# A state-space layer on one core: slots of two pairs instead of one

**Profile.** How to read it: one execution, slowest core, us unless ns; L and a number is a source line. 1 busy time by engine, 2 the same in 40 slices (tenths; PEclk the granted TensorE clock), 3 DMA queues, 4 the chain that set the end, 5 groups by cost and what they waited for, 6 DMA issues and landing times.

```text
span 3380.9 us, 58506 instructions
## 1 busy us (share of the span) xinstructions
PE 3290.5 (97%) x19408; PEld 2690.6 (80%) x19408; DVE 2391.2 (71%) x4134; ACT 2615.3 (77%) x5073; POOL 1815.4 (54%) x1613
## 2 busy tenths in 40 slices
PE   7999999989999999999999999999999999999996
PEld 6888888878887888887887788887888878888884
DVE  6667777767677766776677776777666777666666
ACT  7999999879776767777777777777778777777772
POOL 4777778766544545444445444454444544544453
PEclk8999999999999999999999999999999999999998
DMA  7777777767755556655665555665556655666660
GB/s 241 264 267 271 269 273 274 245 218 252 231 201 180 188 188 195 208 189 181 201 203 190 186 176 194 204 198 186 191 193 203 194 183 181 188 199 202 199 201 28
DMA packets 240167, 696.32 MB, mean 206 GB/s; under 512 B 29952, under 2 KB 67072, under 8 KB 239744
## 3 DMA queue, kind: packets, MB, share of 16 engines
q1 hardware_dynamic: 239872, 692.60, 61.9%
HBM read 577.13 MB, written 115.34 MB: 205 GB/s over the span
## 4 chain that ended last, share of the span: by engine, by line
PE 89%; DVE 7%; issue 2%; ACT 1%; POOL 1%; DMA 0%; DVEq 0%; POOLq 0%; SPq 0%; ACTq 0%
PE pA L585 42%; PE pO L655 20%; PE pY L610 7%; PE pW L621 5%; PE pW L634 4%; PE pW L596 4%; PE pA L756 1%; PE pY L679 1%; DVE conv L1125 1%; PE pW L669 1%; DVE wf L1362 1%; DVE prev L1148 1%; PE pO L756 0%; ACT S L908 0%; DVE acc L1266 0%
## 5 line engine op out<-in xcount | busy, mean ns | idle before, releaser
L585 PE MATMUL pA<-xT,Wc 128*128 128x512 f32 x6876 | 1732.2, 401 | 6.1 <-DVE xT L1238 3.8
L585 PEld LDWEIGHTS pA<-xT,Wc 128*128 128x128 f32 x6876 | 1255.5, 189 | 257.5 <-issue 3.9
L655 PE MATMUL pO<-Wo,gT 128*128 128x512 f32 x3072 | 785.1, 405 | 4.5 <-issue 4.2
L1125 DVE SCALAR_TENSOR_TENSOR conv<-pA,par,conv 128x511 f32<-128x511 f32 x954 | 711.4, 746 | 43.8 <-ACT conv L867 21.2
L655 PEld LDWEIGHTS pO<-Wo,gT 128*128 128x128 f32 x3072 | 572.0, 191 | 136.5 <-issue 16.3
L1549 POOL TENSOR_TENSOR y<-y,yi 128x384 f32<-128x384 f32 x256 | 266.2, 1040 | 730.8 <-DVE yi L1191 730.8
L908 ACT ACTIVATE S<-S,tok 128x128 f32<-128x128 f32 x2048 | 627.7, 389 | 8.3
L1534 POOL TENSOR_TENSOR xw<-xdt,tok 128x384 f32<-128x384 f32 x256 | 215.9, 843 | 499.0 <-DVE xdt L1173 499.0
L892 ACT ACTIVATE sgate<-pA 128x512 f32<-128x512 f32 x255 | 151.2, 593 | 412.7 <-POOL y L1554 406.8
L1160 DVE TENSOR_TENSOR S<-S,Gm 128x1024 f32<-128x1024 f32 x256 | 449.4, 1756 | 5.4 <-ACT S L915 5.4
L1558 POOL TENSOR_TENSOR gT<-y,gT 128x512 fp32r<-128x512 f32 x256 | 374.0, 1461 | 106.2 <-ACT gT L947 99.3
(11 more groups left out here) (185 smaller groups left out, 3630.4 us busy)
## 6 DMA issues: line engine op xcount, KB each, us to landing
Wc<-scratch_wc SPq DMA_DIRECT2D x432, 512.0 KB, 5.9
S<-scratch_cum SPq DMA_DIRECT2D x256, 512.0 KB, 4.5
Wo<-scratch_wo SPq DMA_DIRECT2D x192, 512.0 KB, 4.2
scratch_wc<-Wc SPq DMA_DIRECT2D x144, 512.0 KB, 4.9
EC<-scratch_ec SPq DMA_DIRECT2D x512, 96.0 KB, 2.9
scratch_wo<-Wo SPq DMA_DIRECT2D x64, 512.0 KB, 4.7
raw<-in_wc SPq DMA_DIRECT2D x73, 256.0 KB, 4.4
base<-in_wc SPq DMA_DIRECT2D x71, 256.0 KB, 4.2
```

Of the source, the lines that this page charges most:

```text
L585: mm = pe.matmul(bank_of[n][:, :], Wc[:, w % NW, wl, k, :], xT[:, (u // GROUPS) % 2, xl, k, :], start=(m == 0), stop=(m == 3 * KT - 1))
L655: mm = pe.matmul(pO[c][:, :], gT[:, gl, c * P:(c + 1) * P], Wo[:, q % NO, wl, :], start=(p == 0 and m == 0), stop=(p == XC - 1 and m == 2))
L1125: ins = dve.scalar_tensor_tensor(out=conv[:, t % 2, s:], in0=bank_of[n][:, 0:SEQ - s], scalar=tap_of(kind, q, TAPS - 1 - s), in1=conv[:, t ...
```

**Starting point.**

| | us |
|---|---|
| median of 3 runs | 3382.87 (3378.97 to 3383.38) |
| the profiled execution's own time | 3383.83 |
| its span in the trace | 3380.9 |
| TensorE matmul, busy | 3290.5 (97%) |
| TensorE weight load, busy | 2690.6 (80%) |
| ScalarE, busy | 2615.3 (77%) |
| of that, two groups of 255 table loads | 327.2 each |
| VectorE, busy | 2391.2 (71%) |
| GpSimd, busy | 1815.4 (54%) |
| TensorE in the chain that ended last | 89% of the span |

**Task.**

```python
x = x + layernorm(mamba2(layernorm(x)))        # x: 4 x 512 x 512, float32
x = x + layernorm(ffn(layernorm(x)))           # top 2 of 8 LoRA experts over one base product

def mamba2(x):                                 # 128 heads of 64, state 128, 8 groups
    gate, xBC, dt = split(x @ in_proj_w.T)
    xBC = silu(causal_conv(xBC, taps=4) + conv_b)
    hs, B, C = split(xBC)
    dt = softplus(dt + dt_bias); dA = dt * -exp(A_log)
    cum = cumsum(dA)                           # inside a chunk
    y_intra = ((C @ B.T) * exp(cum_i - cum_j) * dt_j, lower triangle) @ hs
    states  = B.T @ (hs * dt * exp(cum_last - cum))
    prev    = scan over chunks: s = exp(cum_last) * s + states
    y = y_intra + (C * exp(cum)) @ prev + D * hs
    g = groupwise_rmsnorm(y * silu(gate)) * norm_w
    return g @ out_w.T
```

**Patch.** A slot now handles two pairs, a and b = a + 1. Even pairs use bank pY and odd pairs bank pW for everything except the product with the carried states, which stays in pW; xw, prev and EC have two buffers. Both in-chunk products stand one behind the other, and the order of work on each engine is written anew. The softplus of the next batch has its reciprocal cut in halves, one half slot apart. The head of the program has a new order too, and it does the first two pairs' transposes and states before the first slot.

```diff
-SOFT = 9
+SOFT = 10
-        xw = sb("xw", [P, (CH - 1) * P])
-        prev = sb("prev", [P, CH - 1, P])
+        xw = sb("xw", [P, 2, (CH - 1) * P])
+        prev = sb("prev", [P, 2, CH - 1, P])
-        EC = sb("EC", [P, (CH - 1) * P])
+        EC = sb("EC", [P, 2, (CH - 1) * P])
-        SLOTS = range(NPAIR + 1)
+        SLOTS = range(NPAIR // 2)
+        def state_bank(q):
+            return pW if q % 2 else pY
...
             place(k + 2, b, "soft_2")
-            place(k + 3, b, "soft_3")
+            place(k + 3, b, "soft_r")
+            place(k + 4, b, "soft_s")
+            place(k + 5, b, "soft_3")
...
# the items of the ring, in order
+        for m in SLOTS:
+            a, b = 2 * m, 2 * m + 1
+            if is_pair(a + 2):
+                add_item(("x", a + 2))
+                add_item(("x", b + 2))
+                add_item(("g", a + 2))
+            add_third(a)
+            if is_pair(a + 2):
+                add_item(("g", b + 2))
+            add_third(b)
...
# TensorE
                 def turn(q):
                     pe.wait_ge(silued, conv_at["x", q] + 1)
-                    if q > 0:
-                        pe.wait_ge(state_ok, q)
+                    if q % XC == 0:
+                        pe.wait_ge(gm_ok, q // XC + 1)
+                    elif q > 1:
+                        pe.wait_ge(yi_ok if q % 2 else y_ok, q - 1)
...
-                for k in SLOTS:
-                    if k > 0 and is_pair(k + 2):
-                        project("x", k + 2)
-                    if is_pair(k):
-                        within(k)
-                    if is_pair(k + 1):
-                        turn(k + 1)
-                    ...
-                    if is_pair(k - 1):
-                        output(k - 1)
-                    if k < NPAIR - 2:
-                        across(k)
-                    if is_pair(k + 2):
-                        project("g", k + 2)
-                    if is_pair(k + 1):
-                        carry(k + 1)
+                for m in SLOTS:
+                    a, b = 2 * m, 2 * m + 1
+                    u, p = divmod(a, XC)
+                    if 0 < m < NPAIR // 2 - 1:
+                        project("x", a + 2)
+                    if a > 0 and p == 0:
+                        sum_squares(u - 1)
+                    if a > 0:
+                        output(a - 1)
+                    within(a)
+                    within(b)
+                    if is_pair(b + 2):
+                        project("x", b + 2)
+                    across(a)
+                    if p == XC - 2 and u + 1 < UNITS:
+                        score(u + 1)
+                    if is_pair(a + 2):
+                        project("g", a + 2)
+                        turn(a + 2)
+                    across(b)
+                    third(a)
+                    if is_pair(b + 2):
+                        project("g", b + 2)
+                        turn(b + 2)
+                    if p == XC - 2 and u + 1 < UNITS:
+                        turn_b(u + 1)
+                    output(a)
+                    third(b)
+                    if is_pair(a + 2):
+                        carry(a + 2)
+                        carry(b + 2)
...
# ScalarE
+                for m in SLOTS:
+                    ...
+                    if more:
+                        decay_lag(a + 2)
+                        decay(a + 2)
+                        first_tap("x", a + 2)
+                        first_tap("x", b + 2)
+                        silu("x", a + 2)
+                        decay_lag(b + 2)
+                    hi(a)
+                    if more:
+                        silu_gate(a + 2)
+                        silu("x", b + 2)
+                    third_exp(a)
+                    third(a)
+                    if more:
+                        silu_gate(b + 2)
+                    square(a)
+                    hi(b)
+                    square(b)
+                    if extra_of(a):
+                        silu(*extra_of(a))
+                    third_exp(b)
+                    if more:
+                        decay(b + 2)
+                    third(b)
...
# VectorE
+                def soft_r(b, part):
+                    cols = slice(part * SEQ // 2, (part + 1) * SEQ // 2)
+                    dve.reciprocal(vb[:, cols], vb[:, cols]).then_inc(soft, 1)
+                    if part == 1:
+                        dve.tensor_mul(vb, vb, e).then_inc(soft, 1)
...
+                for m in SLOTS:
+                    a, b = 2 * m, 2 * m + 1
+                    more = is_pair(a + 2)
+                    scores(b)
+                    skip(a)
+                    skip(b)
+                    if more:
+                        convolve("x", a + 2)
+                    inherit(a)
+                    if more:
+                        convolve("x", b + 2)
+                        scale_x(a + 2)
+                    inherit(b)
+                    if more:
+                        scale_x(b + 2)
+                        scores(a + 2)
+                    third(a)
+                    third(b)
+                    if more:
+                        advance(a + 2)
+                        advance(b + 2)
...
# GpSimd
+                for m in SLOTS:
+                    ...
+                    sum_y(a)
+                    gate(a)
+                    lo(a)
+                    if more:
+                        weigh_x(a + 2)
+                    sum_y(b)
+                    gate(b)
+                    if more:
+                        weigh_x(b + 2)
+                        sum_squares(a)
+                    lo(b)
+                    if more:
+                        sum_squares(b)
+                    third(a)
+                    third(b)
```

More of the change, by code:

```diff
@@ L185, in place @@
             for step in steps:
-                assert k not in at[step] and k in SLOTS
+                assert k not in at[step] and 0 <= k < NPAIR
                 at[step][k] = n
@@ L209, in layer @@
                 n = CH * b + t
[L210 to L213, removed]
+                k = open_slot(BS * (b - 1) + 32 + 4 * t)
+                place(k - 5, n, "x_load")
+                place(k - 4, n, "x_stats")
+                place(k - 2, n, "x_norm")
                 place(k, n, "pt")
-                k = open_slot(k + 1)
+                if b > 1:
+                    assert {m: i for i, m in at["f_out"].items()}[n - 2 * CH] < k - 5
+                k = open_slot(k + 2)
                 place(k, n, "pd")
@@ L280, in layer @@
         f_at = {}
-        for k in SLOTS:
+        for k in range(NPAIR):
             for which, step in ((2, "ff"), (1, "add_1"), (0, "f_stats")):
@@ L306, in layer, with split_soon, split_late, add_raw @@
         FIRST = [w_at[key] for key in (("b", 0), ("c", 0), ("x", 0), ("g", 0), ("x", 1), ("g", 1))]
[L307 to L324, removed]
+        soon, late = {}, {}
+        for m in range(-1, NPAIR // 2):
+            a, b = 2 * m + 2, 2 * m + 3
+            keys = [("x", a + 2), ("x", b + 2), ("g", a + 2)] if is_pair(a + 2) else []
+            soon[m] = [w_at[key] for key in keys]
+            keys = [extra_of(a)] if extra_of(a) else []
+            keys += [("g", b + 2)] if is_pair(b + 2) else []
+            late[m] = [w_at[key] for key in keys]
+            assert not extra_of(b)
+        def split_soon(m):
+            return [n for n in soon[m] if is_split(*w_by[n])]
+        def split_late(m):
+            return [n for n in late[m] if is_split(*w_by[n])]
+        raw_at, raw_slot = {}, {}
+        def add_raw(m, key):
+            raw_slot[len(raw_at)] = m
+            raw_at[key] = len(raw_at)
+        for n in FIRST + soon[-1] + late[-1]:
+            add_raw(-1, ("t", n))
+        add_raw(-1, ("o", 0))
+        for m in SLOTS:
+            for n in split_soon(m):
+                add_raw(m, ("t", n))
+            for q in (2 * m + 1, 2 * m + 2):
+                if q < BS:
+                    add_raw(m, ("o", q))
+            for n in split_late(m):
+                add_raw(m, ("t", n))
         raw_by = {n: key for key, n in raw_at.items()}
@@ L500, in _, with third @@
                 for n in range(NRAW, len(raw_at)):
-                    if raw_slot[n] < 0:
+                    if raw_slot[n] < 1:
                         load_raw(n)
-                for n in brought[-2]:
+                for n in soon[-1]:
                     store_wc(n)
[L505 to L525, removed]
-                    if is_pair(k + 1):
-                        load_ec(k + 1)
+                def third(k):
+                    if k - 1 in at["store_cum"]:
+                        store_cum(at["store_cum"][k - 1])
+                        store_ec(at["store_cum"][k - 1])
                     if k in at["x_load"]:
@@ L533, in _ @@
                         store_out(at["f_out"][k])
-                    if NPAIR - 8 <= k < NPAIR - 4:
-                        load_fx(LAST + k - (NPAIR - 8))
+                for m in SLOTS:
```

(220 more changed lines are left out.)

199 lines of the change are left out of this document (79 added, 120 removed).

**After the run.** Change in run time: +5.7%.

The changed kernel takes 3574.7 us (median of 4 runs, 3572.8 to 3577.74) against 3382.83 us before (4 runs): a ratio of 1.0571, 95% interval 1.0552 to 1.0589. It is 192 us slower. The forecast was 3347 us.

The account below looks back on a forecast made before the run. The prediction took TensorE, 97% busy, to bound the kernel, with only idle time and lost clock to win: 3383 - 44 (30 of waits, 14 of clock) + 8 for new waits = 3347 us, 3315 to 3385 in 8 of 10 cases.

Parts of the forecast that it names:

- What bounds the kernel: TensorE, busy for 97% of the span; its matmuls stay as they are, so only idle time and lost clock can be won.
- The gain: On TensorE: 30 of 34 us of transposes' waits for VectorE's state chain and 14 us of clock, 44 us in all.
- 14 us of clock: Lost clock won back, of an estimated 15 us around three softplus stages of the next batch.
- the softplus steps: VectorE's reciprocal of 3.35 us halved over two half slots; the 5.1 us wait for GpSimd's sum gets half slots of slack.
- the 8 us that it gave back for new waits: Cost on TensorE of x, x, gate sharing the ring of two banks: 8 us added to the time.
- The strongest way to the other side: Second gate projection 0.6 us late for second x convolution's bank in 128 slots: 77 us, 3416 us; slower had chance 0.13.

**Why the prediction was wrong.**

It forecast 3347 us, faster by 36 us; the kernel took 3574.7 us against 3382.8, slower by 192.

**What bounds the kernel.** That TensorE's order of work bounds it, and that only idle time and clock could change, was right: the same 19408 matmul instructions run, and 148 us more idle and about 38 us more lost clock make 186 of the 190 us between the spans.

**The gain.** The forecast took 44 us as won: 30 of the 34 us in which the transposes waited for VectorE's state chain on a shared bank, and 14 us of clock. Those waits are indeed gone from the changed kernel. The clock was not won: its mean fell from 0.989 to 0.979. And the softplus steps made a new wait: the product with the triangular mask that makes the cumulative sums of the next batch waits 17.8 us for VectorE's last softplus step, which now stands ahead of it in the same slot of two pairs. With these sums one half slot later the changed kernel took 3559.2 us, 15 us less. With the softplus spread alone, on the kernel with slots of one pair, the time was 3361.0 us against 3381.0: 20 us faster.

**The step that failed** is the 8 us that it gave back for new waits, "since x, x, gate now share the ring of two banks". To meet the measured time, with the 44 us left as won, it would have had to be about 236 us. The ring is the two banks pA0 and pA1, which all projections and the side work of a slot take in turn. The prediction checked one meeting in it, the second gate projection against the second x convolution, for a slot that holds nothing else. That meeting cost little: in the changed kernel a gate projection waited for an x convolution 17 times, 6.4 us in all. It did not lay out the slots that also hold a B or C projection or side work. In those, the ring's order is x, x, gate, B, gate, and the next user takes the bank of B while VectorE has not yet convolved it. VectorE did this convolution behind the second pair's scaled x and scores and, in the first batch, behind 3.0 us of weight splitting. TensorE waited 83 us for the bank of a B or C projection.

**The main cause of the measured outcome** is this held bank. With that one convolution moved ahead in VectorE's order and TensorE's order as it was, the kernel took 3483.3 us instead of 3574.7, and all of these 83 us of waits were gone: 91 of the 192 us. With only the 3.0 us of weight splitting moved out of its way it took 3526.9 us, 48 us less, and all nine waits of 3.0 us that the profile puts down to GpSimd's weight split were gone without a change to GpSimd. The rival, a late weight split, falls with that.

**The strongest way to the other side** was named with the right kind of cause, a ring bank that is not yet free, but with the wrong holder: it put 77 us on the gate projection behind the second x convolution, where 6.4 us were measured, and its 3416 us is 159 us short.

**The rest.** Of the 101 us left, the cumulative sums account for about 15, measured on the changed kernel and not together with the moved convolution. With the convolution moved ahead TensorE still idles 175.9 us, against 90.4 before the change. The new waits are many of about 1 us each and at most 4.0 us: 25.9 us for the gate's bank, 28.0 us for the weighted x of GpSimd, 34.9 us for scores and states, 8.8 us for the sum of squares. Two attempts on them, one on top of the other, won little or lost: a third gate buffer gave 11 us (3472.3 us), and the decay tile put ahead in ScalarE's queue cut the scores' and states' waits by 19 us, raised those for the gate's bank and the sum of squares by 23 us, and cost 15 us (3487.6 us). What each of these waits costs by itself is open. A ring of three banks was not tried.

**The clock.** In the changed kernel's first batch waits come again and again, and at some of them the granted clock falls for a few microseconds. These are windows of the changed kernel, the first one 100 us long and the other three around the wait that ends at 331.94 us, and the same 100 us of the kernel before (busy us by engine, granted clock, DMA share, GB/s):

```profile
300.00:400.00 100.00, 90.30 (x531) 74.20 (x531) 62.59 (x104) 72.30 (x149) 70.10 (x53) 0.97 0.68 245
...
325.00:330.00 5.00, 3.92 (x24) 3.23 (x22) 5.00 (x5) 3.42 (x6) 4.57 (x4) 1.00 0.92 289
330.00:335.00 5.00, 3.06 (x8) 2.46 (x8) 3.69 (x12) 3.14 (x5) 4.40 (x4) 0.66 0.85 332
335.00:340.00 5.00, 5.00 (x36) 3.96 (x36) 1.55 (x3) 4.94 (x14) 2.18 (x1) 1.00 0.45 183
```

```profile
300.00:400.00 100.00, 99.92 (x612) 82.26 (x610) 72.25 (x118) 92.44 (x182) 76.55 (x61) 1.00 0.78 268
```

From 330 to 335 us, around the end of that wait of 3.03 us, the mean clock was 0.66: in steps of 1 us it was 1.00 until 331 us, then 0.74, 0.50, 0.50 and 0.55, which is its lower level, 1.2 GHz. From 335 us it was 1.00 again, 2.4 GHz. The 12 matmuls behind the wait took 4.37 us together, where the 12 of the projection at 303.50 us took 3.02. The Trainium skill, page "TensorE: Matmul & The Clock Gate", section "What's actually happening", says that the gate's ratio is set "based on how busy the PE has been recently"; this drop at a wait agrees. Between 500 and 600 us, with waits of up to 4.4 us and TensorE busy for 87.19 of 100 us, the mean was 0.91. The prediction had counted clock only on the side of the gain.

**What to carry to other kernels.**

In a kernel whose TensorE is 97% busy, regrouping its work wins at most the few waits that are there and the clock they cost, and every bank, queue and buffer behind it can lose more. Write out the ring of banks for each kind of slot, those with extra work first, with the time at which the holder's reader ends by that reader's own queue. When a list of waits names an engine, compare the end times of all candidates with the start of the waiter: here one reordering on VectorE removed waits that carried GpSimd's name.

**What the runs showed of the hardware that was not expected.**

Fewer and larger groups of float32 and fp32r matmuls brought TensorE no gain: eight pairs with next to no side work took 99.06 us in the old order, with 0.5 us of waits in them, and 99.93 us in the new one, with 1.3 us of waits. And waits that hardly stand out cost clock too: around the end of one idle time of 3.03 us the granted clock was 0.66 over 5 us and the 12 matmuls behind it took 4.37 us instead of 3.02, and with a few such waits in each 100 us its mean in the first batch was 0.91 to 0.97, where the kernel before had 1.00 from 300 to 400 us.
